# One hybrid network in one kernel: two lanes at the start, an earlier mixture, bias in the routing, last stores on another queue

## The chip, the cores and the metric

One core of one Trainium2 chip runs the whole program. The metric is device time in microseconds (us) of one execution, as the median of several runs. The profile is of one further execution of the same program. Engines are TensorE (PE; its weight loads are PEld), VectorE (DVE), ScalarE (ACT), GpSimd (POOL) and SyncE (SP).

## The reference

The input is eight images of 128 channels and 1024 positions, in all 8192 tokens of 128 channels. Four layers follow each other, and three of them hold an attention with 8 heads of 16 channels over the 1024 tokens of an image.

```python
# layer 0: group norm, attention, projection, residual; layer 1: add sin(W @ coords + b)
w = softmax(q @ k);  x = x + proj(w @ v) ;  x = x + fourier
# layer 2: attention whose scores are zeroed where the hash buckets differ, then a
# mixture of 8 gated experts, the best two weighted
scores = where(same_bucket, q q^T * scale, 0)
# layer 3: three update steps and a last attention, then routing and expert mixture
for _ in range(3):
    q = softmax(q k^T / 4) k
out = softmax(q k^T / 4) v @ Wo + bo
probs = softmax(xf @ gate_w + router_gamma);  combine = top2(probs)
y = sum_e combine_e * (xf @ expert_w_e * gam_e + bias_e)      # added to the tokens
```

## The kernel before, in words

The tokens stay in SBUF as `tok` (128 channels by 8192 tokens). Work on tokens goes by *chunks* of 512 tokens, c = 0 to 15, two to an image; the attention goes by image, here called batch b.

There are six attention *rounds* r: 0 plain, 1 hashed, 2 to 4 the updates, 5 the last one (`FINAL`). A round has eight batches, a batch has two groups g of four heads, and a group has 32 *keys*: PE computes scores for one key tile into one of two PSUM tiles (`score`, L845), ACT takes the exponential into a ring of four tiles (L1000), and PE multiplies by the values two keys later (`weigh`, L862). A batch is therefore 64 positions. Between rounds 1 and 2 lies the first mixture of experts.

All other work is cut into *steps* that `side_plan` (L122) ties to positions 0 to 65 of a batch. At a position, each engine first does its share of the attention and then, in its program order, its part of the steps planned there. The steps of a stage are tables of offsets; `put` and `put_fe` set them at a base position. Each engine runs its own list in order, and semaphores tie the lists together. So a step on PE delays the scores behind it, and a wait on DVE delays every step behind it on DVE.

The stages that the change touches:

- `p1` (chunks 0 to 15): normalise, project to q and k (two PSUM banks `s0` and `s1`), split q and k into three bf16 parts each on DVE (`evict_parts`, L1051 to L1057), project to values, take norms, and store q, k and values to DRAM from POOL (L572, L578). Chunks 0 and 1 run before any attention, in `run_start`, one behind the other; the later ones run at positions of round 0.
- constants: on PE two transposes and three products (L901 and after), on DVE L1450 to L1462; they stand ahead of `run_start`.
- `load_group` on SP (L497, L500, L509): for each group twelve loads of q and k parts and one of values. In nearly all batches the loads are *paced*: each waits until two more keys of an earlier group are weighed. Batch 0 of rounds 0 and 2 is not paced.
- `ff` (`FF_STEPS`), the routing of a chunk in the last round: projection, layer norm, gate, softmax, top two, a transpose of the gates (L809), and the store of the gates.
- `fe` (`FE_STEPS`), the expert mixture of a chunk: eight *units* at every second position, each one PE product of 512 columns and four DVE operations (L1384, L1386); then the *turn*: per 128 tokens one product with the bias (`gate_w`, `spare`) and one product with the identity, both into `s1`; then *out*, a DVE addition to the tokens (L1395) and a store by POOL (L615).

In the last round batch b carries the routing of chunks 2b-2 and 2b-1 (bases 18 and 39) and, from b = 2, the mixtures of chunks 2b-4 and 2b-3 (bases 1 and 33). After the last attention comes a tail (`run_tail`): mixture 12, then routing 14 and 15 in two lanes with mixture 13 between their steps, then mixtures 14 and 15. At the end each engine reads a flag, branches past a slower general program (L2974) and drains (L2963). POOL first waits until all stores have landed.

```python
freed = key_at(r, b, g) - KEYS if (r, b) not in ((0, 0), (2, 0)) else None
...
def paced():
    nonlocal issued
    if freed is not None and issued:
        sp.wait_ge(weighed, freed + 2 * issued)
    issued += 1
```

## Time and profile before

| | us |
|---|---|
| median of 3 runs | 4484.61 (4477.01 to 4487.39) |
| the profiled execution | 4486.84 |
| its span in the trace | 4485.1 |
| PE busy | 4253.7 (95%) |
| ACT busy | 3228.2 (72%) |
| DVE busy | 2053.5 (46%) |
| POOL busy | 417.6 (9%) |

The span runs from the first to the last instruction of the program; 1.7 us of the profiled execution lie around it. Busy times of engines overlap. The end of a matrix product is modelled, and products are pipelined, so a PE that is busy 95% of the time is not at its peak; what bounds a stretch is read from that stretch.

### The profile page before, as it was taken

The numbers are of one execution on the slowest core, as the hardware profiler recorded it, in microseconds if no ns is written. First come the engines' busy times: TensorE is split into PE (matmuls) and PEld (weight loads), VectorE is DVE, ScalarE is ACT, GpSimd is POOL, SyncE is SP. The second block draws the span as 40 slices with busy tenths as digits, with TensorE's granted clock in tenths as the row PEclk, the third lists the DMA queues.
The fourth block names the chain that finished last, engine by engine and source line by source line (L and its number), as shares of the span: only waits on it lengthen the run. The fifth ranks groups of instructions, "written<-read, shape, count | busy, mean of one in ns | idle before, by whom it ended". The sixth has DMA issues, their size and how long they took to land. (4 is left out here: it accounts for less than half of the span.)

```text
span 4485.1 us, 173534 instructions
## 1 busy us (share of the span) xinstructions
PE 4253.7 (95%) x79113; PEld 2423.8 (54%) x79160; DVE 2053.5 (46%) x4484; ACT 3228.2 (72%) x3613; POOL 417.6 (9%) x692
## 2 busy tenths in 40 slices
PE   5999999999999999999999999999999999999996
PEld 2555555555554444444555566666666665555552
DVE  4655444555446566654444443222222233454445
ACT  2787878777884333324888899999999997666660
POOL 1111111100000000000111111100101000000000
PEclk7999999999999999999999999999999999999997
DMA  5433334222232223233333344333333332222210
GB/s 133 119 113 114 98 92 122 77 76 69 76 80 41 67 59 77 60 74 73 95 113 110 109 115 116 97 93 98 94 98 98 96 102 68 65 60 57 57 46 13
DMA packets 173173, 383.31 MB, mean 85 GB/s; under 512 B 35384, under 2 KB 37450, under 8 KB 171852
## 3 DMA queue, kind: packets, MB, share of 16 engines
q1 hardware_dynamic: 132748, 255.94, 21.2%
q0 software_dynamic: 39680, 116.17, 9.9%
q8 instruction: 622, 10.19, 1.0%
q14 instruction: 123, 1.01, 0.1%
HBM read 251.65 MB, written 95.16 MB: 77 GB/s over the span
## 5 line engine op out<-in xcount | busy, mean ns | idle before, releaser
L1000 ACT ACTIVATE ring<-scores 128x1024 f32<-128x1024 f32 x3072 | 2890.0, 1033 | 636.8 <-PE scores L845 631.4
L845 PE MATMUL scores<-ops 96*32 96x256 bf16 (+1 forms) x49152 | 1915.8, 276 | 84.5 <-ACT ring L1000 60.1
L862 PE MATMUL acc<-ring,vop 128*32 128x256 f32 x24576 | 1880.2, 381 | 2.1 <-issue 1.9
L845 PEld LDWEIGHTS scores<-ops 96*32 96x32 bf16 (+1 forms) x49152 | 1085.5, 96 | 1191.9 <-ACT ring L1000 920.3
L862 PEld LDWEIGHTS acc<-ring,vop 128*32 128x32 f32 x24576 | 717.9, 111 | 16.8 <-issue 3.2
L1403 DVE STREAM_TRANSPOSE tq<-acc 128x512 f32<-128x512 f32 x192 | 137.4, 716 | 905.1 <-PE acc L862 834.8
L1024 ACT ACTIVATE ring<-scores,spare 128x512 f32<-128x512 f32 x256 | 175.2, 688 | 493.1 <-PE scores L654 492.9
L654 PE MATMUL scores<-att,weights 128*128 128x512 f32 x1024 | 462.3, 594 | 6.8 <-DVE ring L1486 5.9
L654 PEld LDWEIGHTS scores<-att,weights 128*128 128x128 f32 x1024 | 192.3, 190 | 249.2 <-issue 239.5
L1486 DVE SCALAR_TENSOR_TENSOR ring<-scores,spare,ring 128x512 f32<-128x512 f32 x256 | 190.1, 750 | 282.9 <-ACT ring L1024 282.6
L567 POOL DMA_DIRECT2D att<-anorm x320 | 159.4, 504 | 1306.2 <-DVE anorm L1412 1302.9
L654 PE MATMUL acc<-ring,weights 128*128 128x512 f32 x512 | 240.7, 592 | 1.0 <-DVE ring L1490 1.0
L572 POOL DMA_DIRECT2D qp_scratch<-q_parts x96 | 77.4, 806 | 1570.9 <-DVE q_parts L1047 1356.1
L1490 DVE TENSOR_TENSOR ring<-ring,ops 128x512 f32<-128x512 f32 x256 | 164.3, 684 | 0.0
L654 PEld LDWEIGHTS acc<-ring,weights 128*128 128x128 f32 x512 | 97.2, 190 | 123.8 <-issue 122.0
L1386 DVE SCALAR_TENSOR_TENSOR weights<-side,weights 128x128 f32<-128x128 f32 x384 | 134.2, 350 | 55.7 <-PE side L654 43.8
L654 PE MATMUL side<-weights,att 128*128 128x512 f32 x224 | 129.2, 659 | 20.7 <-DVE weights L1386 19.9
L1412 DVE STREAM_TRANSPOSE anorm<-tq 128x512 f32<-128x512 f32 x192 | 136.6, 711 | 6.6
L1065 DVE TENSOR_REDUCE bmax<-side 128x1 f32<-128x512 f32 x80 | 55.2, 690 | 101.2 <-PE side L654 65.5
L654 PE MATMUL side<-tmp,mats 128*128 128x512 f32 x158 | 88.0, 639 | 2.3 <-DVE tmp L1346 2.3
L1408 DVE TENSOR_TENSOR tq<-tq,rq 128x256 f32<-128x256 f32 x192 | 81.6, 425 | 6.6
L1083 DVE TENSOR_TENSOR kc<-tmp 128x512 f32<-128x512 f32 x32 | 22.2, 692 | 126.0 <-ACT tmp L960 126.0
(273 smaller groups left out, 2491.1 us busy)
## 6 DMA issues: line engine op xcount, KB each, us to landing
ops<-qp_scratch SPq DMA_DIRECT2D x672, 128.0 KB
ops<-kp_scratch SPq DMA_DIRECT2D x480, 128.0 KB
qp_scratch<-q_parts POOLq DMA_DIRECT2D x96, 384.0 KB, 3.9
ops<-gate_scratch SPq DMA_DIRECT2D x128, 256.0 KB
val_scratch<-vst POOLq DMA_DIRECT2D x96, 256.0 KB, 4.4
vop<-val_scratch SPq DMA_DIRECT2D x48, 512.0 KB, 3.5
vop<-ktok_scratch SPq DMA_DIRECT2D x48, 512.0 KB, 4.4
att<-anorm POOLq DMA_DIRECT2D x320, 64.0 KB, 2.8
```

The lines of the kernel that those rows point to most:

```text
L567: pool.dma_start(into[(g * GH + j) * D:(g * GH + j + 1) * D, b * L:(b + 1) * L], anorm[32 * j:32 * j + D, g, :]).then_inc(att_stored[g], 16)
L654: return pe.matmul(out, lhsT, rhs, start=start, stop=stop)
L845: ins = pe.matmul(into[c:c + 32, j * QW:(j + 1) * QW], k_op[g][0:K, j, kt * 128 + c:kt * 128 + c + 32], q_op[g][0:K, j, qq * QW:(qq + 1) * ...
L862: ins = pe.matmul(acc[hf][32 * j:32 * j + 2 * D, lo:lo + QW], v_op[g][:, kt, j, :], ring[:, w % RINGS, j * QW:(j + 1) * QW], start=(kt == ...
L1000: act.activation(vtile[:] if item is None else ring[:, w % RINGS, :], scores[n % 2][:], ACT.Exp, scale=ROUND_SCALE[r]).then_inc(probs_read ...
L1024: act.activation(silu_a[m], scores[m][:, 0:CH], ACT.Silu, bias=b1[:, k % E, m:m + 1]).then_inc(silu_set, 1)
L1386: ins = dve.scalar_tensor_tensor(out=into, in0=y, scalar=gate, in1=into, op0=ALU.mult, op1=ALU.add)
L1403: dve.transpose(tq[:].rearrange("p k e -> p (k e)"), acc[hf][:]).then_inc(acc_used, 1)
L1408: link(dve.tensor_tensor(tq[:, :, 0:D], tq[:, :, 0:D], rq[:].to_broadcast([128, HALF // 32, D]), ALU.mult))
L1412: dve.transpose(anorm[:, g, hf * HALF:(hf + 1) * HALF], tq[:].rearrange("p k e -> p (k e)")).then_inc(norm_done, 1)
L1486: dve.scalar_tensor_tensor(out=act_t[e % 2][m], in0=scores[m][:, CH:], scalar=b1[:, e, 2 + m:3 + m], in1=silu_a[m], op0=ALU.add, op1=ALU.m ...
L1490: dve.tensor_tensor(act_t[e % 2][m], act_t[e % 2][m], gate_bc[u][:, e, :], ALU.mult).then_inc(act_ready, 1)
```

## The change

Six things are changed.

1. Chunks 0 and 1 of `p1` run step by step side by side. Chunk 1 has a set of its own (`second_chunk`): both halves of `scores[0]` as banks, and tiles in the ring and in `kst`. The Fourier addition to these two chunks moves behind the values.
2. The constants of PE and DVE come after `run_start`. PE waits for the three programs of the start before it takes `s0` and `s1` for them.
3. Group 1 of batch 0 in rounds 0 and 2 is loaded paced, as the others are.
4. The bias of the experts moves from the turn into the routing: one PE product of 8 rows by 512 columns into the routing's bank (`bias`) and one DVE addition to the tokens (`rest`). The turn is now four transposes. In the routing the transpose of the gates and the store of the gates stand one offset earlier.
5. In the last round batch b carries mixtures 2b-3 (base 1, from b = 2) and 2b-2 (base 42, from b = 1). The tail has mixture 13, routing 14 and 15 with nothing between, then mixtures 14 and 15.
6. SP issues the stores of chunks 13, 14 and 15, and SP waits for all stores at the end instead of POOL.

```diff
-FF_STEPS = {0: "proj", 1: "add", 2: "mean", 3: "ctr", 5: "var", 7: "std", 8: "xn", 10: "gate", 11: "logit", 13: "gexp", 14: "top", 19: "tr",
-            20: "store"}
+FF_STEPS = {0: "proj", 1: "add", 2: "mean", 3: "ctr", 5: "var", 7: "std", 8: "xn", 10: "gate", 11: "logit", 13: "gexp", 14: "top", 18: "tr",
+            19: "store", 20: "bias", 21: "rest"}
 FE_STEPS = {**{2 * u: f"unit{u}" for u in range(2 * CT)}, 4 * CT + 1: "turn", 4 * CT + 2: "out"}
 ROUTER_STEPS = {0: "sum", 1: "gam", 3: "beta", 4: "bias"}
...
     put(start, 0, "gn", 0, GN_STEPS)
-    for h in range(2):
-        put(start, 12 * (h + 1), "p1", h, P1_STEPS)
+    for off, step in P1_STEPS.items():
+        for h in range(2):
+            start.setdefault(10 + off, []).append(("p1", h, step))
+    order += [("p1", 0), ("p1", 1)]
     p2 = 0
...
         if r == FINAL and b:
             drains[r, b] = DRAINS_AT["ff"]
             if b > 1:
-                for h in range(2):
-                    put_fe(here, 1 + 32 * h, 2 * (b - 2) + h)
+                put_fe(here, 1, 2 * b - 3)
+            put_fe(here, 42, 2 * b - 2)
             for h in range(2):
                 put(here, 18 + 21 * h, "ff", 2 * (b - 1) + h, FF_STEPS)
     order += [("ff", NCH - 2), ("ff", NCH - 1)]
...
     tail = {}
-    put_fe(tail, 0, NCH - 4)
+    put_fe(tail, 0, NCH - 3)
     for i, step in enumerate(FF_STEPS.values()):
         for h in range(2):
-            tail.setdefault(20 + 2 * i, []).append(("ff", NCH - 2 + h, step))
-    for i, step in enumerate(FE_STEPS.values()):
-        tail.setdefault(22 + 2 * i, []).append(("fe", NCH - 3, step))
-    put_fe(tail, 50, NCH - 2)
-    put_fe(tail, 70, NCH - 1)
+            tail.setdefault(20 + i, []).append(("ff", NCH - 2 + h, step))
+    put_fe(tail, 40, NCH - 2)
+    put_fe(tail, 60, NCH - 1)
     return start, place, drains, moe, tail, {p: i for i, p in enumerate(order)}
...
+        class Chunk:
...
+        usual_chunk = Chunk((s0[:], s1[:]), xn[:], ctr[:], tmp[:], nsq, q_parts[:], k_parts[:], vst[:])
+        second_chunk = Chunk((scores[0][:, 0:CH], scores[0][:, CH:]), ring[:, 0, 0:CH], ring[:, 0, CH:], ring[:, 1, 0:CH], bf16_of(ring[:, 1, CH:]),
+                             bf16_of(ring[:, 2, 0:3 * CH // 2]), bf16_of(ring[:, 3, 0:3 * CH // 2]), kst[:])
+
+        def p1_of(c):
+            return second_chunk if c == 1 else usual_chunk
+
...
         def unit_bank(c, u):
-            return scores[1][:, 0:CH] if c >= NCH - 4 and u % 2 else s1[:]
+            return scores[1][:, 0:CH] if c >= NCH - 3 and u % 2 else s1[:]
...
-                freed = key_at(r, b, g) - KEYS if (r, b) not in ((0, 0), (2, 0)) else None
+                freed = key_at(r, b, g) - KEYS
+                if (r, b) in ((0, 0), (2, 0)) and g == 0:
+                    freed = None
...
+            for c in range(NCH - 3, NCH):
+                sp.wait_ge(f_out, c + 1)
+                sp.dma_start(a["out"][c // 2][:, (c % 2) * CH:(c % 2 + 1) * CH], out_tile[c % 2]).then_inc(last_out[c % 2], 16)
+
+            for u, (usual, last) in enumerate(((7, 1), (6, 2))):
+                sp.wait_ge(out_done[u], 16 * usual)
+                sp.wait_ge(last_out[u], 16 * last)
...
                     pool.wait_ge(p1_q, c + 1)
-                    store_rows(qp_dram, b * 3 * C, q_parts[:], c)
+                    store_rows(qp_dram, b * 3 * C, p1_of(c).q_parts, c)
                     pool.wait_ge(p1_k, c + 1)
-                    store_rows(kp_dram, b * 3 * C, k_parts[:], c)
+                    store_rows(kp_dram, b * 3 * C, p1_of(c).k_parts, c)
                     pool.wait_ge(p1_vset, c + 1)
-                    store_tokens(val_dram, vst, c)
+                    store_tokens(val_dram, p1_of(c).vst, c)
...
-                elif stage == "fe" and step == "out":
+                elif stage == "fe" and step == "out" and c < NCH - 3:
                     pool.wait_ge(f_out, c + 1)
                     pool.dma_start(a["out"][b][:, (c % 2) * CH:(c % 2 + 1) * CH], out_tile[c % 2]).then_inc(out_done[c % 2], 16)
...
-            for u in range(2):
-                pool.wait_ge(out_done[u], 16 * B)
...
+                    elif step == "bias":
+                        pe.wait_ge(f_set, c + 1)
+                        mm(bank[:], bias3, gate_t[c % 2]).then_inc(f_bias, 1)
...
                         pe.wait_ge(f_acc, (c + 1) * 2 * CT)
                         for k in range(CT):
-                            here = s1[:, k * 128:(k + 1) * 128]
-                            mm(here, bias3, gate_t[c % 2][:, k * 128:(k + 1) * 128], start=True, stop=False)
-                            ins = mm(here, mixed[c % 2][:, k, :], mat("ident"), start=False, stop=True)
+                            ins = pe.transpose(s1[:, k * 128:(k + 1) * 128], mixed[c % 2][:, k, :], mat("ident"))
                         ins.then_inc(f_ps, 1)
...
+
+            pe.wait_ge(fourier_arg, 1)
+            run_start(side)
+            pe.wait_ge(side_free, 3)
             pe.transpose(s0[:, 0:128], mat("q3"), mat("ident"))
...
-            run_start(side)
...
+                    at = p1_of(c)
                     if step == "xn":
-                        dve.tensor_scalar(xn[:], part(tok, c), gn_cols[:, 4:5], gn_cols[:, 6:7], ALU.mult, ALU.add).then_inc(p1_xn, 1)
-                        if c == 0:
-                            dve.wait_ge(fourier_done, 1)
-                            link(dve.tensor_scalar(fourier[:], fourier[:], col("proj0b"), None, ALU.add))
-                        dve.tensor_tensor(part(tok, c), part(tok, c), fourier[:, (c % 2) * CH:(c % 2 + 1) * CH], ALU.add)
+                        dve.tensor_scalar(at.xn, part(tok, c), gn_cols[:, 4:5], gn_cols[:, 6:7], ALU.mult, ALU.add).then_inc(p1_xn, 1)
+                        if c > 1:
+                            dve.tensor_tensor(part(tok, c), part(tok, c), fourier[:, (c % 2) * CH:(c % 2 + 1) * CH], ALU.add)
                     elif step == "q":
                         dve.wait_ge(p1_qk, c + 1)
-                        if stores_before[stage, n]:
+                        if c > 1:
                             dve.wait_ge(parts_out, stores_before[stage, n])
...
+                        values_out(at.banks[0], "v0b", at.vst).then_inc(p1_vset, 1)
                         dve.wait_ge(p1_vset, c + 1)
+                        if c < 2:
+
+                            if c == 0:
+                                dve.wait_ge(fourier_done, 1)
+                                link(dve.tensor_scalar(fourier[:], fourier[:], col("proj0b"), None, ALU.add))
+                            dve.tensor_tensor(part(tok, c), part(tok, c), fourier[:, (c % 2) * CH:(c % 2 + 1) * CH], ALU.add)
                     elif step == "bound":
...
+                    elif step == "rest":
+
+                        dve.wait_ge(f_bias, c + 1)
+                        dve.tensor_tensor(part(tok, c), part(tok, c), bank[:], ALU.add).then_inc(f_rest, 1)
+                        dve.wait_ge(f_rest, c + 1)
...
-                        if c > 1:
+                        if c == NCH - 1:
+                            dve.wait_ge(last_out[1], 16)
+                        elif c > 1:
                             dve.wait_ge(out_done[c % 2], 16 * (c // 2))
...
             dve.memset(vst[:], 1.0).then_inc(ones_set, 1)
+            dve.memset(kst[:], 1.0).then_inc(ones_set, 1)
...
-            dve.tensor_copy(head_bf[:], mat("head_avg"))
+            link(dve.tensor_copy(head_bf[:], mat("head_avg")))
+            run_start(side)
+
             dve.tensor_tensor(centre, mat("ident"), mat("head_avg"), ALU.subtract)
...```

The first place is PE in the start, from the Fourier product (`four_w`) to the first scores. `side` are the banks `s0` and `s1`, `mats` holds the constant matrices. Before:

```order
L654 MATMUL scores<-ring,four_w 128x512 x2
L901 MATMUL side<-mats 128x128
L902 MATMUL side<-mats 128x128
L654 MATMUL side<-anorm 128x128 x2
L654 MATMUL side<-cols,anorm 128x2
L654 MATMUL side<-gn_pair,mats 128x2
L654 MATMUL side<-xn,mats 128x512 x2
L654 MATMUL side<-mats,xn 128x128 x4
L654 MATMUL side<-ksq,head_bf 128x512 x2
L654 MATMUL side<-xn,mats 128x512 x2
```

And with the change:

```order
L679 MATMUL scores<-ring,four_w 128x512 x2
L679 MATMUL side<-gn_pair,mats 128x2
L679 MATMUL side<-xn,mats 128x512 x2
L679 MATMUL scores<-ring,mats 128x512 x2
L679 MATMUL side<-mats,xn 128x128 x4
L679 MATMUL scores<-mats,ring 128x128 x4
L679 MATMUL side<-ksq,head_bf 128x512 x2
L679 MATMUL scores<-ring,head_bf 128x512 x2
L932 MATMUL side<-mats 128x128
L933 MATMUL side<-mats 128x128
```

Both chunks' q and k products now stand together, and the two constant transposes come behind the second chunk's norms.

The second place is PE in batch 7 of the last round, around the last turn of that batch (`weights` holds the mixed experts, `gate_w` the gates, `spare` the bias, `gsm` the small tiles of the routing). Before; the pair of the last two rows stands four times in a row:

```order
L654 MATMUL side<-spare,att 128x8 x4
L845 MATMUL scores<-ops 32x256 x16
L862 MATMUL acc<-ring,vop 32x256 x4
L654 MATMUL side<-gate_w,spare 128x128
L654 MATMUL side<-mats,weights 128x128
```

And with the change:

```order
L835 MATMUL side<-mats,gsm 8x128 x4
L872 MATMUL scores<-ops 32x256 x16
L889 MATMUL acc<-ring,vop 32x256 x4
L872 MATMUL scores<-ops 32x256 x16
L889 MATMUL acc<-ring,vop 32x256 x4
L855 MATMUL side<-mats,weights 128x128 x4
L679 MATMUL side<-gate_w,spare 128x512
```

Eight products of 128 columns became four transposes, and one bias product of 512 columns, which belongs to the routing of the next chunk, stands behind them.

The third place is SP at the end of the program, with what it waits for. Before:

```order
L509 DMA vop<-val_scratch 128x1024 [waits weighed]
L516 DMA tok<-tok_scratch 128x1024 [waits tok_in,nq_set]
L2974 TENSOR_LOAD rerun [waits rerun_set]
L2974 ISA x2
L2974 COMPARE_AND_BRANCH
```

And with the change:

```order
L529 DMA vop<-val_scratch 128x1024 [waits weighed]
L536 DMA tok<-tok_scratch 128x1024 [waits tok_in,nq_set]
L583 DMA out<-kst 128x512 [waits f_out]
L583 DMA out<-vst 128x512 [waits f_out]
L583 DMA out<-kst 128x512 [waits f_out]
L3015 TENSOR_LOAD rerun [waits last_out1,out_done1,rerun_set,last_out0,out_done0]
```

Three stores and the wait for all stores are now ahead of SP's read of the flag. On POOL they are gone: its last work is a store of attention results.

## Rows read from the trace of the kernel before

**Rows 1.** The page: busy time, share of the span and instructions by engine.

```profile
PE 4253.7 (95%) x79113; PEld 2423.8 (54%) x79160; DVE 2053.5 (46%) x4484; ACT 3228.2 (72%) x3613; POOL 417.6 (9%) x692
```

**Rows 2.** Stretches of single batches, L1000 alone: length, ACT busy, granted clock, DMA share, GB/s.

```profile
67.00:153.74 86.74, 60.78 (x64) 0.92 0.47 112
153.74:230.71 76.97, 60.39 (x65) 1.00 0.39 112
2091.75:2173.74 81.99, 60.78 (x64) 1.00 0.48 117
2254.60:2335.54 80.94, 60.74 (x66) 1.00 0.37 107
...
3582.87:3641.92 59.05, 58.91 (x65) 1.00 0.35 97
...
3704.04:3775.21 71.17, 60.19 (x65) 1.00 0.28 77
```

**Rows 3.** The same for batches 2 to 7 of the last round: first, last, sum.

```profile
3775.21:3876.52 101.31, 61.99 (x65) 0.95 0.21 59
...
4276.53:4375.05 98.52, 61.71 (x65) 0.98 0.14 40
sum 599.84, ACT 371.21; mean ACT 61.87
```

**Rows 4.** Timeline of the start: start, duration, instructions, in brackets idle before and releaser.

```profile
13.34 0.28 DVE L1450 TENSOR_TENSOR anorm<-mats 128x128 f32<-128x128 f32 x1
...
17.34 1.29 DVE L1117 BATCH_NORM_STATS2 gn_six<-tok 128x6 f32<-128x512 f32 x2
...
22.18 3.78 PE L654 MATMUL side<-xn,mats 128*128 128x512 f32 x4 [2.35 <-DVE xn L1135]
...
26.00 0.75 DVE L1051 TENSOR_SCALAR q_parts<-side,cols 128x512 bf16<-128x512 f32 x1 [2.48 <-PE side L654]
...
29.09 0.75 DVE L1051 TENSOR_SCALAR k_parts<-side,cols 128x512 bf16<-128x512 f32 x1
...
46.57 1.51 POOL L578 DMA_DIRECT2D val_scratch<-vst  x2 [0.17 <-issue]
...
50.76 0.34 SPq L497 DMA_DIRECT2D ops<-kp_scratch  x1
...
65.91 1.90 PE L845 MATMUL scores<-ops 96*32 96x256 bf16 x32 [18.97 <-DMA ops<-qp_scratch]
```

**Rows 5.** Timeline, PE in the first batch of round 0: one projection twice.

```profile
82.16 2.72 PE L654 MATMUL side<-xn,mats 128*128 128x512 f32 x3 [5.15 <-issue]
...
99.72 1.98 PE L654 MATMUL side<-xn,mats 128*128 128x512 f32 x4 [0.92 <-DVE xn L1135]
```

**Rows 6.** DMA queues from 70 to 82 us: packets, MB, share of 16 engines.

```profile
q1 hardware_dynamic: 772, 1.54, 94.4%
q8 instruction: 1, 0.02, 0.7%
```

**Rows 7.** Timeline of ACT behind a unit, behind a turn, behind four transposes (L762).

```profile
4351.66 1.02 ACT L1000 ACTIVATE ring<-scores 128x1024 f32<-128x1024 f32 x1 [1.01 <-PE scores L845]
...
4362.34 1.02 ACT L1000 ACTIVATE ring<-scores 128x1024 f32<-128x1024 f32 x1 [3.29 <-PE scores L845]
...
2122.27 1.03 ACT L1000 ACTIVATE ring<-scores 128x1024 f32<-128x1024 f32 x1 [0.52 <-PE scores L845]
```

**Rows 8.** Timeline of DVE in the tail: three of the out additions, behind three turns.

```profile
4396.40 0.69 DVE L1395 TENSOR_TENSOR vst<-tok,side 128x512 f32<-128x512 f32 x1 [5.52 <-PE side L654]
...
4447.29 0.69 DVE L1395 TENSOR_TENSOR vst<-tok,side 128x512 f32<-128x512 f32 x1 [3.94 <-PE side L654]
...
4468.58 0.69 DVE L1395 TENSOR_TENSOR kst<-tok,side 128x512 f32<-128x512 f32 x1 [5.72 <-PE side L654]
```

**Rows 9.** Stretches of the tail: length, busy of PE, PEld, DVE, ACT, POOL, clock, DMA, GB/s.

```profile
4396.40:4428.80 32.40, 24.45 (x68) 11.78 (x68) 26.06 (x100) 3.07 (x6) 0.57 (x1) 0.76 0.02 9
4428.80:4448.00 19.20, 14.22 (x34) 5.42 (x32) 13.25 (x37) 0.00 (x0) 0.55 (x1) 0.86 0.04 15
```

**Rows 10.** Lines L2974 and L2963 (end of each engine): duration ns, first and last start.

```profile
L2974 SPq TENSOR_LOAD <-rerun x1: 467/467/467, 4318.2 to 4318.2; - x1
...
L2963 SPq DRAIN  x1: 51/51/51, 4322.9 to 4322.9; - x1
...
L2963 POOLq DRAIN  x1: 9295/9295/9295, 4475.6 to 4475.6; - x1
```

**Rows 11.** Line L615, the stores of the result: us from issue to landing.

```profile
DMA to landing us min/median/max: 2.3/2.3/4.5
```

More of the change, by code:

```diff
@@ L408, in fast @@
             "proj", "gate", "arg", "exp", "ones", "tr", "set"))
+        f_bias, f_rest = sem("f_bias"), sem("f_rest")
         f_y, f_acc, f_ps, f_out = sem("f_y"), sem("f_acc"), sem("f_ps"), sem("f_out")
         out_done = [dma_sem(f"out_done{u}") for u in range(2)]
+        last_out = [sem(f"last_out{u}") for u in range(2)]
         waited = sem("waited")
@@ L1156, in side @@
-                        norm_max(s0, 0, 1, c)
+                        norm_max(at.banks[1], 0, 0, c)
+                        norm_max(at.banks[0], 0, 1, c)
                         free(stage, n)
@@ L1432, in vector @@
             dve.memset(bmax[:], 0.0).then_inc(ones_set, 1)
-            dve.wait_ge(ones_set, 4)
+            dve.wait_ge(ones_set, 5)
             for j in range(GH):
```

48 lines of the change are left out of this document (24 added, 24 removed).

## The prediction

> **What bounds the kernel now.** I read the page first. PE is busy 95% of the span, ACT 72%, DVE 46% [rows 1]. That is an average over stages, so I cut the trace into batches next. A batch of an update round, with little beside the attention, takes 59.05 us at full clock, and ACT is busy 58.91 of it [rows 2]. There the exponentials bound the time, and a step on PE shows as idle time of ACT. The first batch of round 0 takes 86.74 us, the second 76.97 [rows 2]. In the last round a batch with two routings takes 71.17 us [rows 2], and the six batches with two routings and two mixtures 599.84 in all, 99.97 each [rows 3]. The granted clock is 1.00 in the former and 0.95 to 0.98 in the latter. Then I read the timelines of both ends, because there nothing overlaps: 65.91 us pass before the first score [rows 4], and the tail has PE, DVE and the stores one behind the other [rows 8, 9].
>
> **The sum, term by term**, against the profiled execution of 4486.84 us (span 4485.1, 1.7 around it). The median of the runs, 4484.61, lies 2.2 below it.
>
> *Start.* Both chunks are bound by DVE and PE in turn. The constants stand on DVE from 13.34 to 17.34 [rows 4]; behind the start they lie under the loads, which take until 65.91, so group norm begins 4.0 us earlier. Then the two q and k product pairs of 3.78 us each [rows 4] run back to back, from about 18.2 to 25.8, and DVE evicts the first chunk under the second's products. One eviction of three parts takes 29.09 - 26.00 = 3.09 us [rows 4]. From 22.1: first q; 0.7 waiting for the second pair; second q, two k, to about 35; two value additions and the moved Fourier additions, to 37.7. POOL's last value store, 1.51 us of issue, then ends near 40.3, where it ended at 48.08 [rows 4]. SP's first load comes 2.7 us after that, as before, so at about 43.1 where it was at 50.76. The loads need their 15.1 us up to the first score as they did. **-7.6**; -6 if POOL's six other issues are as late as the additions, -8.5 if the Fourier additions cost DVE nothing. The added memset falls into DVE's wait for the Fourier product and costs nothing; without that cover it is about 1 us.
>
> *Paced loads, round 0.* At 77 PE stands still for 5.15 us with nothing to wait for in the profile [rows 5], while SP's queue keeps the DMA engines 94.4% busy and one block of instructions is fetched [rows 6]. I read it as a late fetch. It leaves PE at half clock: three of four products take 2.72 us, where later all four take 1.98 [rows 5]. With the 0.7 of the first product the pair took 1.4 too long. Loads every two keys leave the engines free in between, and the batches that are paced show no such stop. **-6.6**; the ends are 0 (the stop stays) and -8.2 (the first batch also comes to within 1.6 us of the second).
>
> *Paced loads, round 2.* Its first batch takes 81.99 us and the third 80.94 [rows 2]. **-1.0**; between 0 and -1.05. The loads of group 1 end about eight keys before they are needed, and the other transfers that SP issues behind them are used rounds later.
>
> *Last round.* A routing costs (71.17 - 59.05) / 2 = 6.06 us, a mixture (99.97 - 71.17) / 2 = 14.40. ACT sits idle 1.01 us behind a unit and 3.29 behind a turn [rows 7], so 14.40 is eight units (8.1), the turn and 3.0 of waits behind DVE and of half clock. The new turn is four transposes, for which round 2 has a row: 0.52 [rows 7]. So a mixture falls by 2.77. The bias product is as wide as a unit, and I price it at 1.01 more per routing; its DVE addition lies beside the attention. Batches 2 to 7: 6 x (2 x 1.01 - 2 x 2.77) = -21.1. Batch 1 gains a mixture: 11.63 + 2.02 = +13.7. **-7.5**, with the 3.0 of waits unchanged. Two things pull there. Down: the clock falls only in batches with turns [rows 2, 3]; about 7% of 599.84 us at half rate, some 42 us, cost about half that if all of it goes: -28. Up: a mixture now lies wholly beside the second routing, with a drain and the top-two search between its units, about 3.5 us more per batch in seven batches: +17. I keep the middle, since both have the same size.
>
> *Tail.* Behind the last unit DVE waits 5.52, 3.94 and 5.72 us for the turns of the mixtures that come first and last [rows 8]. Transposes take about 0.8 at full and 1.6 at half clock; with 1.6 the three save 3.9 + 2.3 + 4.1 = 10.3. The routing of two chunks with a mixture between took 32.40 us, DVE busy 26.06 of it; the mixture behind it has 13.25 of DVE work [rows 9]. Without the mixture 32.40 - 13.25 = 19.2 stay, plus 1.4 for the two new additions: the low end, 20.6. The high end is 32.4, nothing gained. The chain goes from PE to DVE to ACT and back for every step, and gaps that the mixture filled now stand open, so I take 25, nearer to the low end because DVE was idle for only 6.3 us there: -7.4. The mixture that left the tail is the one priced in batch 1. **-17.7**; from -13 to -22.
>
> *End.* The last addition ends at 4469.27 [rows 8], the span at 4485.1: 15.8 us. It holds POOL's store, 2.3 us to landing [rows 11], the flag, the branch, and a drain of POOL of 9.295 us [rows 10]. Now POOL is done before the tail, and its drain lies under some 75 us of it. SP's own way from the flag to its drain's end took 4322.95 - 4318.2 = 4.75 us [rows 10]. With 0.3 to issue, 2.3 to land and 0.2 of barrier that is 7.6. **-8.2**; a landing up to the largest 4.5 [rows 11] gives -6.0, a quicker one -9.
>
> The sum is -48.6: 4438.2 for a profiled execution, and 2.2 less for the median: **4436 us**.
>
> **The rivals.**
>
> 1. *The stop at 77 us stays.* For: it ends as "issue", and the fetch itself is short in the rows (0.7% of twelve us on 16 engines). Against: it stands in the one stretch where SP's loads fill the engines for 28 us on end. Its place is the first batch, its price the 6.6 and 1.0 above: 4443.6. By the Trainium skill (DMA: Bandwidth & Descriptors, Queues, rings and completion order) every DMA engine takes the queue rows that have work in turn, a packet from each. By that rule the depth of SP's row would not hold up a fetch on its own row, pacing would not help, and the time is that of this rival. The trace so far is against it: PE stood 5.15 us just while SP's row was deep [rows 5, 6].
> 2. *The end does not move,* because POOL's drain follows the end of all work, whoever issues the stores. For: it is 180 times as long as SP's [rows 10], and nothing shows what it waits for. Against: the drains of the other engines come when each is done. 4436 + 8.2 = 4444.2.
> 3. *DVE becomes the bound of the second half of batches 1 to 7*, where a mixture, a routing, a drain and the new addition meet. PE starts a unit when DVE has taken the one before, so DVE's other steps stand in front of the scores. At 3.5 us a batch it is 4436 + 24.5 = 4460.5. If it is all of a routing's DVE work (half of 26.06 - 13.25, 6.4 us [rows 9]) with two additions of 0.69 and the uncovered bias product of 1.01, it is 8.8 us a batch, 61.6 in all: **4497.6, slower than before**. It decides the sign from 48.6 / 7 = 6.9 us a batch. For: 3.0 us of such waits per mixture stand in the trace now. Against: that half has about 20 us of DVE work in some 50 us.
>
> **How the numbers follow.** About 0.2% (9 us) is what a measurement of this kernel can tell from no change. My forecast has 0.70, rival 1 has 0.11, rival 2 0.07, rival 3 at its small price 0.06, between its prices, where it meets the old time, 0.03, and at its full price 0.03. All but the last two are faster: 0.94, 0.03, 0.03. The range takes in the last round down to 16 us below the forecast and rivals 1 and 2 singly or together (4451.8) with a tail 4 us longer: 4420 to 4456. Rival 3 is left out, and the rest of the spread of the last round.
>
> **What would show it.** First load of SP near 43 us, first score near 58. No stop of PE over 1 us in the first batch, which takes about 80 us. ACT idle about 0.5 behind a turn and 1.0 behind a bias product; batches 2 to 7 near 96.5, batch 1 near 85. The tail from the last exponential to the last addition near 76 us, its routing near 25. The span ends about 7.6 us after the last addition, with POOL's drain long before. It is wrong if DVE's steps put waits of over 3 us in front of units in the last round, if a half-clock stretch spreads, or if a load that is now paced arrives after its group is due.

## The result, and the profile after

The changed kernel takes **4429.85 us** (median of 4 runs, 4429.40 to 4432.34); the kernel before took 4486.0 beside it (4 runs, 4477.01 to 4489.01). The ratio is 0.9879, 95% interval 0.9867 to 0.9892: 1.2% faster. The forecast was 4436, the range 4420 to 4456. The profiled execution took 4429.56 us with a span of 4427.9, 57.2 us less than the span before. The parts in this table are measured between the same events of both traces and add up to that.

| part of the span | before, us | after, us | difference | forecast |
|---|---|---|---|---|
| start, up to the first exponential | 67.00 | 60.09 | -6.9 | -7.6 |
| round 0 | 630.26 | 620.94 | -9.3 | -6.6 |
| round 1 and the experts behind it | 1394.49 | 1393.68 | -0.8 | 0 |
| round 2 | 605.20 | 605.11 | -0.1 | -1.0 |
| rounds 3 and 4 | 944.97 | 944.74 | -0.2 | 0 |
| last round | 733.13 | 722.03 | -11.1 | -7.5 |
| tail, last exponential to last addition | 94.22 | 74.37 | -19.9 | -17.7 |
| end | 15.8 | 6.9 | -8.9 | -8.2 |

The start, in the timeline (start, duration, instructions, in brackets the idle time before and what ended it):

```profile
13.56 1.29 DVE L1147 BATCH_NORM_STATS2 gn_six<-tok 128x6 f32<-128x512 f32 x2
...
18.40 3.78 PE L679 MATMUL side<-xn,mats 128*128 128x512 f32 x4 [2.35 <-DVE xn L1166]
...
21.98 3.03 PE L679 MATMUL scores<-ring,mats 128*128 128x512 f32 x4
...
38.33 1.51 POOL L605 DMA_DIRECT2D val_scratch<-kst  x2
...
43.84 0.34 SPq L517 DMA_DIRECT2D ops<-kp_scratch  x1
...
59.00 1.90 PE L872 MATMUL scores<-ops 96*32 96x256 bf16 x32 [14.72 <-DMA ops<-qp_scratch]
```

Group norm starts 3.8 us earlier than in [rows 4], and the second chunk's products follow the first's at once. POOL's last value store is issued by 39.84, but SP's first load comes 4.0 us behind it and not 2.7. The first exponential starts at 60.09 here and at 59.30 to 59.79 in the ten other runs that have this start, so a start is known to about 0.8 us.

The first batch of round 0 and the second, the first and third of round 2, and batch 1 of the last round (the exponentials alone: length, ACT busy, granted clock, DMA share, GB/s):

```profile
60.09:137.84 77.75, 60.55 (x65) 0.97 0.41 126
137.84:214.78 76.94, 60.36 (x65) 1.00 0.38 112
2074.71:2156.94 82.23, 60.86 (x65) 0.98 0.40 119
2237.58:2318.50 80.92, 60.72 (x65) 1.00 0.36 106
3686.66:3773.94 87.28, 60.91 (x65) 0.98 0.23 66
```

The first batch is now 0.8 us from the second; in [rows 2] it was 9.8 away. The first batch of round 2 has not become shorter; its granted clock is 0.98 now and was 1.00. Batches 2 to 7 of the last round, first, last and sum:

```profile
3773.94:3869.43 95.49, 61.84 (x65) 1.00 0.21 63
...
4250.96:4346.59 95.63, 61.80 (x65) 1.00 0.14 41
sum 572.65, ACT 370.86; mean ACT 61.81
```

They take 95.44 us each where [rows 3] had 99.97, and the granted clock is 1.00 in all six. What PE waited for from DVE in batch 3 of the last round, before and then after (total us, times, longest):

```profile
PE side L654 <- DVE weights L1386: 2.6, 3, 1.4
...
PE side L654 <- DVE att L1349: 0.4, 1, 0.4
```

```profile
PE side L679 <- DVE weights L1424: 4.0, 3, 2.3
...
PE side L679 <- DVE gate_w L1401: 0.3, 1, 0.3
PE side L679 <- DVE tmp L1381: 0.2, 1, 0.2
```

PE's waits for DVE have grown, from 3.0 us to 4.5. The batch became shorter all the same. The tail in four stretches, from the last exponential to the additions that close mixture 13, the last routing, and mixtures 14 and 15 (length, busy PE, PEld, DVE, ACT, POOL, clock, DMA, GB/s):

```profile
4346.59:4364.25 17.66, 12.42 (x30) 4.42 (x31) 13.89 (x37) 0.00 (x0) 1.93 (x4) 0.86 0.10 16
4364.25:4388.39 24.14, 15.16 (x41) 6.09 (x40) 16.44 (x71) 3.07 (x6) 0.00 (x0) 0.71 0.03 12
4388.39:4404.22 15.83, 11.05 (x20) 3.26 (x18) 11.91 (x33) 0.00 (x0) 0.00 (x0) 0.82 0.00 0
4404.22:4420.96 16.74, 12.08 (x20) 3.81 (x20) 11.92 (x33) 0.00 (x0) 0.00 (x0) 0.81 0.04 16
```

DVE's waits for the turns of the tail, 5.52, 3.94 and 5.72 us in [rows 8], are 1.15, 0.81 and 0.81. The second of them:

```profile
4403.53 0.69 DVE L1435 TENSOR_TENSOR vst<-tok,side 128x512 f32<-128x512 f32 x1 [0.81 <-PE side L855]
```

The end of each engine (duration ns, first and last start):

```profile
L3004 POOLq DRAIN  x1: 9050/9050/9050, 4354.9 to 4354.9; - x1
...
L3004 SPq DRAIN  x1: 51/51/51, 4427.6 to 4427.6; - x1
```

POOL's drain is as long as in [rows 10], but it begins at 4354.9, behind POOL's last store of attention results and under the tail. SP's ends the span, 6.9 us behind the last addition.

### The profile page after: what moved, and what is told of

The parts are those of the page before. It is cut to its first block, busy times and chain, and to the rows that moved or that the text cites. A ratio compares the mean times of both kernels' runs of the same rounds, so it can differ in the third digit from the quotient of the medians.

```text
span 4427.9 us, 173242 instructions
## 1 busy us (share of the span) xinstructions
PE 4204.8 (95%) x78953; PEld 2382.7 (54%) x79000; DVE 2062.4 (47%) x4501; ACT 3227.3 (73%) x3613; POOL 414.7 (9%) x689
## 4 chain that ended last, share of the span: by engine, by line
PE 60%; ACT 27%; DVE 9%; issue 3%; DMA 0%; SPq 0%; POOL 0%; ACTq 0%; DVEq 0%
ACT ring L1030 26%; PE scores L872 17%; PE acc L889 14%; PE side L679 12%; PE scores L679 10%; PE acc L679 5%; DVE weights L1424 2%; PE acc L894 1%; DVE kc L1114 1%; DVE tmp L1116 0%; DVE kc L1113 0%; DVE gsm L1130 0%; ACT tmp L990 0%; ACT tmp L989 0%; DVE tq L1443 0%
## 5 line engine op out<-in xcount | busy, mean ns | idle before, releaser
L1030 ACT ACTIVATE ring<-scores 128x1024 f32<-128x1024 f32 x3072 | 2889.1, 1032 | 612.8 <-PE scores L872 607.6
L872 PE MATMUL scores<-ops 96*32 96x256 bf16 (+1 forms) x49152 | 1906.8, 275 | 77.3 <-ACT ring L1030 58.7
L889 PE MATMUL acc<-ring,vop 128*32 128x256 f32 x24576 | 1871.2, 380 | 1.7 <-issue 1.4
L872 PEld LDWEIGHTS scores<-ops 96*32 96x32 bf16 (+1 forms) x49152 | 1080.6, 96 | 1189.0 <-ACT ring L1030 940.2
L889 PEld LDWEIGHTS acc<-ring,vop 128*32 128x32 f32 x24576 | 715.0, 111 | 14.5 <-issue 2.1
L679 PE MATMUL scores<-att,weights 128*128 128x512 f32 x1024 | 462.3, 594 | 6.7 <-DVE ring L1527 5.8
L679 PEld LDWEIGHTS scores<-att,weights 128*128 128x128 f32 x1024 | 192.4, 190 | 249.2 <-issue 239.5
L679 PE MATMUL acc<-ring,weights 128*128 128x512 f32 x512 | 240.7, 592 | 1.0 <-DVE ring L1531 1.0
L679 PE MATMUL side<-weights,att 128*128 128x512 f32 x232 | 135.8, 668 | 32.3 <-DVE weights L1424 31.4
L679 PEld LDWEIGHTS acc<-ring,weights 128*128 128x128 f32 x512 | 97.2, 190 | 123.8 <-issue 122.0
L1424 DVE SCALAR_TENSOR_TENSOR weights<-side,weights 128x128 f32<-128x128 f32 x400 | 139.7, 349 | 51.6 <-PE side L679 39.3
L679 PE MATMUL side<-tmp,mats 128*128 128x512 f32 x158 | 88.0, 639 | 2.1 <-DVE tmp L1381 2.1
L1422 DVE TENSOR_SCALAR weights<-side,weights 128x128 f32<-128x128 f32 x64 | 22.4, 350 | 132.8 <-PE side L679 132.6
```

Source lines behind the costliest of these rows:

```text
L679: return pe.matmul(out, lhsT, rhs, start=start, stop=stop)
L872: ins = pe.matmul(into[c:c + 32, j * QW:(j + 1) * QW], k_op[g][0:K, j, kt * 128 + c:kt * 128 + c + 32], q_op[g][0:K, j, qq * QW:(qq + 1) * ...
L889: ins = pe.matmul(acc[hf][32 * j:32 * j + 2 * D, lo:lo + QW], v_op[g][:, kt, j, :], ring[:, w % RINGS, j * QW:(j + 1) * QW], start=(kt == ...
L1030: act.activation(vtile[:] if item is None else ring[:, w % RINGS, :], scores[n % 2][:], ACT.Exp, scale=ROUND_SCALE[r]).then_inc(probs_read ...
L1424: ins = dve.scalar_tensor_tensor(out=into, in0=y, scalar=gate, in1=into, op0=ALU.mult, op1=ALU.add)
```

## The experiments

All are edits of the changed kernel, compared with its 4429.85 us and with the rows above. The ratios are against the kernel before. Lines of an edit that are left out are marked with three dots.

**Pacing undone.**

```diff
-                freed = key_at(r, b, g) - KEYS
-                if (r, b) in ((0, 0), (2, 0)) and g == 0:
-                    freed = None
+                freed = key_at(r, b, g) - KEYS if (r, b) not in ((0, 0), (2, 0)) else None
```

> The changed kernel with the pacing alone undone: in the first batches of rounds 0 and 2 the loads of group 1 are issued all at once again. If the full queue of SP holds up a fetch of PE's instructions: PE stands still for about 5 us in the first batch, which takes 84 to 87 us where the changed kernel takes 77.75, and the time is 6.6 to 9.3 us longer, 4436.5 to 4439. If the stop came of where the old start put the fetch, or of anything else than these loads: no stop over 1 us, the first batch within 1 us of 77.75, and the time within 2 us of 4430. The first two batches of round 2 took 162.9 us together before and after, so either theory expects them there within 0.5.

Measured: 4439.54 us (4436.99 to 4440.71), ratio 0.9903 [0.9885, 0.9921]; the first batch took 85.67 us. Its PE timeline, and the DMA queues from 62 to 76 us:

```profile
68.27 0.70 PE L677 MATMUL side<-xn,mats 128*128 128x512 f32 x1
74.69 2.72 PE L677 MATMUL side<-xn,mats 128*128 128x512 f32 x3 [5.72 <-issue]
```

```profile
q1 hardware_dynamic: 821, 1.62, 85.8%
q8 instruction: 2, 0.03, 1.1%
```

The stop of [rows 5] is back, at the same projection, now at 69 instead of 77 us: it goes with the loads, not with a time. The paced loads are worth 7.9 us of the first batch's 9.0. The other 1.1 was not traced; the runs with paced loads differ by 1.4 among themselves there (77.47 to 78.87).

A full queue alone does not make the stop. In the kernel before, the first batch of round 2 was not paced either. From 2092 to 2104 us:

```profile
q1 hardware_dynamic: 854, 1.60, 106.5%
q8 instruction: 1, 0.02, 0.9%
```

SP's queue was as full as in round 0 and a block of instructions was fetched beside it, but PE had no wait over 1.3 us in that batch.

Round 2's first batch took 80.89 us without pacing, and its first two 161.5, where both theories expected 162.9. The runs that keep the pacing show 80.8 to 82.8 for the first batch, so pacing gains nothing in that place.

**The last stores on POOL again**, with its wait for all stores.

```diff
-            for c in range(NCH - 3, NCH):
-                sp.wait_ge(f_out, c + 1)
-                sp.dma_start(a["out"][c // 2][:, (c % 2) * CH:(c % 2 + 1) * CH], out_tile[c % 2]).then_inc(last_out[c % 2], 16)
...
-                elif stage == "fe" and step == "out" and c < NCH - 3:
+                elif stage == "fe" and step == "out":
```

> The changed kernel with the last three stores, and the wait for all stores, on POOL again. If POOL's drain of 9 us begins when POOL itself is done: it ends the span again, about 15.8 us behind the last addition instead of 6.9, and the time is 8.2 to 8.9 us longer, 4438 to 4439. If the end waits for the landing of the stores and not for that drain: within 2 us of 4430.

Measured: 4439.27 us (4436.32 to 4443.72), ratio 0.9899 [0.9882, 0.9917]. The end of POOL in its profile:

```profile
L2997 POOLq DRAIN  x1: 9295/9295/9295, 4432.5 to 4432.5; - x1
```

The last addition ended at 4424.18 and the span at 4442.0: 17.8 us, 10.9 more than with SP. The drain belongs to POOL's own end.

**The first batch's start, one half of the change at a time.** One edit, shown here, puts the two projections one behind the other again; another, not shown, puts the constants ahead of group norm again.

```diff
-    for off, step in P1_STEPS.items():
-        for h in range(2):
-            start.setdefault(10 + off, []).append(("p1", h, step))
+    for h in range(2):
+        put(start, 12 * (h + 1), "p1", h, P1_STEPS)
```

> The changed kernel with the first batch's two projections one behind the other again (in their own buffers and banks), the constants still later. If the second lane carries what is left of the start's gain beside the 4.0 us of the constants: the first exponential starts near 63.0 instead of 60.1, and the time is 2.9 to 3.6 longer. If the loads or the stores set the first score: within 0.5 us of 60.1.

> The changed kernel with the constants ahead of group norm again, the two lanes kept. If they are 4.0 us of DVE ahead of the chain: group norm starts 4 us later, and the first exponential near 64.1 instead of 60.1. If group norm waits for its data or its table anyway: within 1 us of 60.1.

Measured once each: 4434.46 and 4434.14 us. The first exponential starts at 62.91 and at 63.43. Against 60.09 the second lane is worth 2.8 us and the moved constants 3.3, of 6.9 in all; against the other runs' 59.30 to 59.79 each is up to 0.8 more. With the projections one behind the other SP's first load comes 2.7 us behind POOL's last value store again (44.27 to 46.95), with the constants first it comes 4.0 behind. So the longer step came with the second lane.

**The bias product in the turn again**, mixtures as changed.

```diff
...
-                            ins = pe.transpose(s1[:, k * 128:(k + 1) * 128], mixed[c % 2][:, k, :], mat("ident"))
+                            here = s1[:, k * 128:(k + 1) * 128]
+                            mm(here, bias3, gate_t[c % 2][:, k * 128:(k + 1) * 128], start=True, stop=False)
+                            ins = mm(here, mixed[c % 2][:, k, :], mat("ident"), start=False, stop=True)
...
```

> The changed kernel with the bias product as four narrow products inside the turn again and none in the routing; the mixtures stay half a batch behind. By products alone a batch of the last round gains 2 x 1.01 for the routings and loses 2 x 2.77 for the turns, 3.5 us more: 98.9 for batches 2 to 7, and the tail is about 11 us longer. If the narrow products are also what the clock falls behind: granted clock 0.95 to 0.98 in those batches, a unit behind a turn at half clock, 100 to 102 us each, 4470 to 4480. If the clock fell before because PE waited for DVE there: granted clock 1.00, 98.9 us each, 4460 to 4465.

Measured: 4467.11 us (4464.91 to 4471.12), ratio 0.9962 [0.9947, 0.9977]. Batches 2 to 7:

```profile
3776.00:3874.52 98.52, 61.77 (x66) 1.00 0.21 61
3874.52:3974.47 99.95, 61.66 (x65) 0.98 0.21 60
3974.47:4076.14 101.67, 61.97 (x65) 0.97 0.20 59
...
sum 601.55, ACT 370.73; mean ACT 61.79
```

The one batch at full clock takes 98.52, what the products alone give. The other five are at 0.97 or 0.98 and take 1.4 to 3.2 us more. But the half-clock stretches do not stand at the turn. PE in batch 3, the last unit of the second mixture and then its turn:

```profile
3960.63 1.97 PE L679 MATMUL side<-weights,att 128*128 128x512 f32 x2 [2.32 <-DVE weights L1423]
...
3966.68 0.48 PE L679 MATMUL side<-gate_w,spare 8*128 8x128 f32 x2
```

The unit at position 56, behind a wait of 2.32 us for DVE, takes 1.97 us, at half clock; the turn begins six us later, at full clock. Of the seven stretches in these six batches five begin at this unit, two at the gate products of the first routing behind a wait of 1.10 us for ACT, and none at a turn. In the kernel before, seven of nine begin in the old turn or within 0.2 us of its end. The changed kernel has the same wait in front of the same unit. Here are its batches 1 and 3:

```profile
3761.79 2.02 PE L679 MATMUL side<-weights,att 128*128 128x512 f32 x2 [2.31 <-DVE weights L1424]
...
3954.24 1.12 PE L679 MATMUL side<-weights,att 128*128 128x512 f32 x2 [2.31 <-DVE weights L1424]
```

One is at half clock and one at full clock, behind the same wait. So neither theory holds as it stands: the clock fell again, but not behind the narrow products. What decides whether it falls behind such a wait no run shows.

The tail grew by 6.1 us and not by 11, because without bias products the last routing is quicker.

**The mixtures in their old places**, four transposes as turn.

```diff
...
-                put_fe(here, 1, 2 * b - 3)
-            put_fe(here, 42, 2 * b - 2)
+                for h in range(2):
+                    put_fe(here, 1 + 32 * h, 2 * (b - 2) + h)
...
-    put_fe(tail, 0, NCH - 3)
+    put_fe(tail, 0, NCH - 4)
+    put_fe(tail, 20, NCH - 3)
...
```

> The changed kernel with the mixtures in the places of the kernel before: none in batch 1, two in each of batches 2 to 7 from positions 1 and 33, four in the tail, of which the first two stand ahead of the routing pair. The turn of four transposes and the bias product in the routing stay. Batch 1 loses a mixture and takes 73 us instead of 87.28, the tail gains one of 17.7. If the half-clock stretches of the kernel before came of the places: granted clock 0.95 to 0.98 in batches 2 to 7 again, 97 us or more each, 4443 or more. If they came of the turns and the places cost DVE waits only: granted clock 1.00, 92 to 95.4 us each, 4413 to 4434.

Measured: 4468.61 us (4467.52 to 4473.33), ratio 0.9972 [0.996, 0.9983]. The second theory fell, and the first holds by its numbers, though the stretches stand elsewhere than in the kernel before. Batches 2 to 7, and PE in one of them beside DVE:

```profile
3759.06:3858.22 99.16, 62.06 (x66) 0.98 0.20 61
...
sum 594.72, ACT 372.11; mean ACT 62.02
```

```profile
3917.56 1.13 PE L680 MATMUL side<-weights,att 128*128 128x512 f32 x2
...
3918.80 1.51 DVE L1425 SCALAR_TENSOR_TENSOR weights<-side,weights 128x128 f32<-128x128 f32 x4 [3.32 <-PE side L680]
...
3920.34 0.69 DVE L1407 TENSOR_TENSOR tok<-tok,side 128x512 f32<-128x512 f32 x1
...
3921.14 1.12 PE L680 MATMUL side<-att,mats 128*128 128x512 f32 x2 [2.45 <-DVEq L1072]
```

PE stands 2.45 us in front of the second routing's first product, until DVE has released the routing's bank. DVE's last addition of the first routing (L1407) stands behind the mixture's accumulation (L1425). ACT then waits 4.82 us for the scores. From position 42 the mixture does not stand there. Each of these six batches has one half-clock stretch, and it begins behind this wait. The tail took 104.96 us, 12.9 more than the changed kernel's with the 17.7 of one more mixture; its first 31.6 us, to the end of the first mixture, have a granted clock of 0.59.

Together with [rows 3] this gives a table for batches 2 to 7, from one profile each. A batch at 0.98 takes 1.4 to 1.6 us more than one at 1.00 (99.95 against 98.52 above, and for the changed kernel's last round 96.91 against 95.33 in two profiles), one at 0.97 about twice that (101.67). The last column is an estimate: it takes 1.5 us off a batch at 0.98, 3.0 at 0.97 and 4.5 at 0.95.

| places of the mixtures | turn | mean batch, us | granted clock | PE waiting for DVE in batch 3, us | mean batch at full clock, estimate |
|---|---|---|---|---|---|
| old | old | 99.97 | 0.96 | 3.0 | 96.7 |
| old | four transposes, bias in the routing | 99.12 | 0.98 | 6.4 | 97.6 |
| half a batch behind | old | 100.26 | 0.98 | 4.2 | 98.5 |
| half a batch behind | four transposes, bias in the routing | 95.44 | 1.00 | 4.5 | 95.4 |

Either edit alone moves a batch by less than 1 us; both together give 4.5. About 3.3 of them are the clock. At full clock the new turn gains about 3.1 in the new places, close to the 3.5 of the products alone. In the old places it loses about 0.9: the waits there grow by 3.4, in front of the bias product (1.49) and of the second routing's first product (the 2.45 above). The new places cost waits too, 1.2 with the old turn and 1.5 in all.

**The second-half mixture in other positions.** In the changed kernel ACT waits for the units at 54 and 56:

```profile
3950.73 1.94 ACT L1030 ACTIVATE ring<-scores 128x1024 f32<-128x1024 f32 x2 [2.14 <-PE scores L872]
3956.03 1.02 ACT L1030 ACTIVATE ring<-scores 128x1024 f32<-128x1024 f32 x1 [3.36 <-PE scores L872]
```

First the last two units later, then all eight earlier (the second routing's last four steps two positions later).

```diff
...
-            put_fe(here, 42, 2 * b - 2)
+            put_fe(here, 42, 2 * b - 2, (42, 44, 46, 48, 50, 52, 57, 59, 62, 63))
...
```

> The changed kernel with the last two units of the second-half mixture later: positions 57 and 59 instead of 54 and 56, the turn at 62 instead of 59. In the changed kernel ACT waits 3.15 and 4.38 us for the scores behind these two units where other units cost 2.0, since DVE has the drain of position 51 and the top-two search of position 53 in front of them: 3.5 us a batch, 24.7 in seven batches. If that is a matter of order: batches 2 to 7 take 91.9 to 93 us instead of 95.4, and the time is 4405 to 4413. If DVE's work in that half is the bound, the wait moves to the units at 57 and 59 or to the turn: 95 us each, within 5 us of 4430.

```diff
...
-            put_fe(here, 42, 2 * b - 2)
+            put_fe(here, 40, 2 * b - 2, (40, 42, 44, 46, 48, 50, 52, 55, 62, 63))
...
```

> The changed kernel with the second-half mixture two positions earlier and closer: units at 40, 42, 44, 46, 48, 50, 52 and 55, so that no unit waits for one that stands behind the top-two search of position 53, and with the last four steps of the second routing two positions later (59 to 62 instead of 57 to 60), the turn at 62. If the 3.5 us a batch are DVE's order alone: all of it goes, 91.9 us in batches 2 to 7 and 80 to 84 in batch 1, less than with the last two units later (92.9 to 94.8), 4401 to 4408. If the top-two search is only moved onto the gate turn or the mixture's turn: 93 to 95, 4410 to 4425.

Measured: 4411.67 us (4408.7 to 4414.36), ratio 0.9838 [0.982, 0.9855], and 4420.31 (4419.46 to 4422.38), ratio 0.9864 [0.9847, 0.988]. Batches 2 to 7 take 93.84 and 94.53 us in the mean. The first takes 2.4 us out of a batch at full clock, two thirds of what its first theory wanted, and has half-clock stretches in three of the six batches. The second misses its first theory: the wait moved to position 41,

```profile
3923.59 1.02 ACT L1031 ACTIVATE ring<-scores 128x1024 f32<-128x1024 f32 x1 [1.02 <-PE scores L873]
3927.18 1.02 ACT L1031 ACTIVATE ring<-scores 128x1024 f32<-128x1024 f32 x1 [2.56 <-PE scores L873]
```

where the mean product waits for an addition that stands behind the first unit on DVE.

**The tail's mixture between the steps of the last routing**, whole and by half.

```diff
-    put_fe(tail, 0, NCH - 3)
...
+            tail.setdefault(2 * i, []).append(("ff", NCH - 2 + h, step))
+    for i, step in enumerate(FE_STEPS.values()):
+        tail.setdefault(2 + 2 * i, []).append(("fe", NCH - 3, step))
```

> The changed kernel with the mixture of chunk 13 again between the steps of the routing of chunks 14 and 15, as the kernel before has it. In the changed kernel the two stand one behind the other, 17.66 + 24.14 = 41.8 us. If the chain of the routing leaves gaps that the mixture fills: 30.3 (what DVE is busy in both) to 34 us, 8 to 11 us less, 4419 to 4422. If DVE takes the mixture's steps ahead of the routing's and lengthens that chain by as much: within 2 us of 4430.

Measured: 4436.55 us (4431.35 to 4441.61), ratio 0.9892 [0.9875, 0.9908]. The tail took 80.13 us instead of 74.37. DVE at its head:

```profile
4354.61 0.71 DVE L1453 STREAM_TRANSPOSE anorm<-tq 128x512 f32<-128x512 f32 x1
4361.60 0.75 DVE L1377 SCALAR_TENSOR_TENSOR tok<-side,cols,tok 128x512 f32<-128x512 f32 x1 [6.28 <-PE side L680]
```

PE's product in front of this addition waited for them:

```profile
4359.52 2.04 PE L680 MATMUL side<-att,mats 128*128 128x512 f32 x2 [6.47 <-DMA att<-anorm]
```

The routing needs the last attention results back from their stores, and the mixture stood behind its first product. The last round of this profile is 4.6 us longer as well, with the same code, by half-clock stretches in its batches 2 and 3. In the changed kernel the mixture covers these 6.28 us. The next edit puts four units ahead and four between:

```diff
+    for at, step in zip((0, 2, 4, 6, 15, 21, 25, 29, 33, 35), FE_STEPS.values()):
+        tail.setdefault(at, []).append(("fe", NCH - 3, step))
...
+            tail.setdefault(8 + 2 * i, []).append(("ff", NCH - 2 + h, step))
```

> The changed kernel with half of the mixture of chunk 13 ahead of the last routing pair and half between its steps. The run with all of it between showed the pair's first addition waiting 6.28 us for the last attention results, a wait that the mixture covers in the changed kernel. If that wait was what ate the gain: the first four units cover it, the others fill gaps of the routing, and mixture and routing take 34 to 38 us instead of 41.8, 4422 to 4427. If the steps between lengthen the routing's chain, or leave PE at half clock in it: 41 us or more, 4429 to 4437.

Measured: 4424.69 us (4423.99 to 4426.95), ratio 0.9874 [0.9858, 0.9891]. Mixture and routing, which took 41.8:

```profile
4346.85:4383.41 36.56, 26.49 (x69) 10.63 (x70) 30.17 (x107) 3.07 (x6) 1.93 (x4) 0.76 0.07 15
```

**Parts together.** The edit with earlier units, the halved mixture and round 2 without pacing:

> Both of the last two edits together, and round 2's first batch loaded without pacing. If they add up: the sum of their two differences from 4430, less up to 1 us for round 2, whose first batch took 80.9 us without pacing and 81.2 to 82.8 with it; 4395 to 4407 if both do what their first theory says. If the edits share a cause (a stretch at half clock in the tail that either of them removes): less than the sum by 2 us or more.

Measured: 4411.99 us (4411.1 to 4414.84), ratio 0.9847 [0.983, 0.9863]. The single edits gave -9.5 and -5.2 against 4429.85, and -17.9 is 3.2 more than their sum; batches 2 to 7 took 3.1 us less than with the earlier units alone, with one stretch at half clock instead of three. A last try for the second half of the batch:

```diff
...
+            put_fe(here, 42, 2 * b - 2, (42, 44, 46, 48, 50, 52, 55, 60, 63, 64))
...
```

> The parts that helped, together: the second-half mixture from position 42 again, its last two units at 55 and 60 and its turn at 63, the last four steps of the second routing at 59 to 62, half of the mixture of chunk 13 between the last routing pair's steps, and round 2's first batch without pacing. With the units from 40 a wait of 1.6 us came up at position 41, where the addition that the mean waits for stood behind the first unit on DVE; with the units at 57 and 59 one of 1.8 us at 57, where the gate turn waits for the top-two search. If both are DVE's order: neither is there, 92 us in batches 2 to 7 where no stretch is at half clock, and 4398 to 4408. If the search stays in front of something in any order: 93 to 95, 4408 to 4416.

Measured: 4419.86 us (4417.84 to 4424.95), ratio 0.9866 [0.9849, 0.9882], which is 4 us above the rival's range. In batch 3 PE has no wait over 0.5 us at positions 54 to 59, but now ACT shows

```profile
3954.03 1.02 ACT L1032 ACTIVATE ring<-scores 128x1024 f32<-128x1024 f32 x1 [1.02 <-PE scores L874]
3957.62 1.02 ACT L1032 ACTIVATE ring<-scores 128x1024 f32<-128x1024 f32 x1 [2.57 <-PE scores L874]
```

at position 61, where the bias product waits 1.49 us for a store behind unit 7 on DVE. A half-clock stretch stands behind this wait in each of batches 2 to 7, and the batches take 95.0 us.

The best versions, 4411.67 and 4411.99, beat both kernels. The one with the units at 57 and 59 and the halved tail mixture was not run.

## Why the prediction was right, point by point

*Start* (-7.6 forecast, -6.9 measured). The sequence was as forecast, up to POOL's last store at 39.84 for 40.3. The step that missed is "2.7 us after that, as before": SP's first load came 4.0 behind, as in every run with the second lane. Constants and lane came out 0.7 to 0.8 smaller than priced, which is as much as a start differs from run to run.

*Pacing* (-6.6 and -1.0; -9.3 for all of round 0 and -0.1). The stop vanished with pacing and came back without it, so rival 1 is out. The step from there to a fetch held up by the depth of SP's queue is not shown: in round 2 that queue was as full, and PE did not stop. By the Trainium skill (DMA: Bandwidth & Descriptors, Queues, rings and completion order) the engines take the queue rows in turn. Here PE stood 5.72 us beside a queue at 85.8% and pacing did help, so what the prediction made of that rule, that pacing would not help, is out; the fetch beside the full queue of round 2 does not speak against the rule itself. What held PE in round 0 stays open. In round 2 the step failed: a wait of 1.06 us at one position did go, but the batch's opening stood at half clock (0.98 for the batch, 1.00 before), and 82.23 us came out for 81.99.

*Last round* (-7.5; -11.1). Here the number came nearer than its terms. Batch 1 grew by 16.1 us for the 13.7 forecast, batches 2 to 7 shrank by 27.2 for 21.1. The forecast made its 21.1 of products alone, the turn's 2.77 and the bias product's 1.01, and kept 6.0 us of waits and half clock a batch as they were. They did not stay. Of the 4.5 us that a batch lost, about 3.3 are the clock, and products and waits together gave 1.3 for the forecast's 3.5. The two pulls, which it left out as being of one size, both came: down by some 19 us in the six batches, up by PE's waits for DVE, from 3.0 to 4.5 us a batch. ACT waits 3.5 us longer for the units at 54 and 56 than for others, the very number of rival 3, but waits in the old places went. That the down pull won, and that the forecast still lay near, is luck, as its sum left both out. Its sentence that the clock falls only in batches with turns misreads [rows 2], where the first batch of round 0 has 0.92; and with the new turn it still fell, in the old places in all six batches. One sign that it had named for being wrong, waits of over 3 us in front of units, did show in ACT's row (3.36 us; PE's own wait there is 2.31).

*Tail* (-17.7; -19.9). The turns gave 12.3 for 10.3: 4.4, 3.4 and 4.5 us for mixtures 13, 14 and 15 against the stretches in their places before. The term that was mis-sized is the wait behind four transposes, 1.6 us in the forecast and 0.81 to 1.15 measured. The routing took 24.14 us for 25. Of that the bias was under-priced: only 1.4 us of additions were counted, while two products of 2.07 and 1.91 us, at half clock, stand there too; without them and with the old turn the tail was 6.1 us longer, not 11.

*End* (-8.2; -8.9). 6.9 us for 7.6; rival 2 is out.

*Rival 3*, DVE as the bound of the second half, did not come at any of its prices against the old time: the waits grew by 1.5 us a batch, less than its smallest price of 3.5. But it names what is left: in every order tried some step of PE waits behind DVE there. DVE is busy for only 48.3 of a batch's 95.4 us, so this is the order of its steps and not their sum.

## What to carry to other kernels

Two edits of the same place can be worth nothing singly and much together. Before adding prices, split a stretch into products, waits and granted clock, and price each edit in the other's presence: a gain in products was eaten here by new waits in one version and by the clock in another. Where several stages share one engine's list, moving work ends with whatever then stands behind the longest step, even if that engine is idle half of the time; list what each product waits for before choosing positions. Ahead of a gap between stages, check what else the work in it covers: the mixture that looked serial in the tail was hiding 6.3 us of stores and loads.

## What was not expected of the hardware

- POOL's drain at the end takes 9.05 to 9.3 us wherever it stands, and starts with POOL's own end: at 4354.9 when its last store was one of attention results at the head of the tail, at 4432.5 when it had the last stores. SP's takes 0.05.
- With SP's queue at 86 to 94% of the DMA engines, PE stopped for 5.15 to 5.72 us in round 0 with no wait in the profile, and went on as that queue ran empty. With the same queue at 106.5% in round 2 it did not stop.
- The granted clock fell behind the products of the old turn in the kernel before, but elsewhere behind PE's waits for DVE of 2.31 to 2.45 us, of 1.49 us in one run, and behind waits of 1.10 us for ACT. A wait of one length, in front of the same unit of the same code, was followed by half clock in one batch and by full clock in another. The changed kernel's last round showed such stretches in one or two of batches 2 to 4 in four other runs: 98.36 and 97.20 us with the stores on POOL, 98.50 and 96.91 with the mixture between, and two runs with one batch at 97.0, where the changed kernel's own profile has 95.3 to 95.6. Differences of 2 to 5 us between two versions can be that.
